# One pass for the gates of six sorted head pairs in an attention and mixture-of-experts layer

**Trace summary.** How to read it: one execution, slowest core, us unless ns; L and a number is a source line. 1 busy time by engine, 2 the same in 40 slices (tenths; PEclk the granted TensorE clock), 3 DMA queues, 4 the chain that set the end, 5 groups by cost and what they waited for, 6 DMA issues and landing times.

```text
span 513.8 us, 11045 instructions; the slowest of 8 cores (505.0 to 513.8 us)
## 1 busy us (share of the span) xinstructions
PE 480.2 (93%) x3538; PEld 404.7 (79%) x3538; DVE 339.6 (66%) x647; ACT 284.6 (55%) x513; POOL 113.8 (22%) x103
## 2 busy tenths in 40 slices
PE   4699968997899998999999999999999999999995
PEld 4578856895788987889897888788887888788784
DVE  3467565798486986869766242567667667667664
ACT  2447533844547756477577645555555555555542
POOL 4064304003004003040015022222222222222200
PEclk8789987999799999999999999999999999999999
DMA  8723030020111001002002002111112121111002
GB/s 199 214 72 95 10 81 6 3 73 6 32 47 43 1 3 47 3 1 66 19 3 83 22 22 61 41 45 59 42 44 61 41 46 58 44 48 35 1 1 82
DMA packets 14583, 23.90 MB, mean 47 GB/s; under 512 B 2880, under 2 KB 7104, under 8 KB 14528
## 3 DMA queue, kind: packets, MB, share of 16 engines
q1 hardware_dynamic: 13952, 22.03, 14.8%
q10 hardware_dynamic: 576, 1.17, 0.9%
HBM read 20.04 MB, written 1.05 MB: 41 GB/s over the span
## 4 chain that ended last, share of the span: by engine, by line
PE 82%; DVE 5%; issue 4%; DMA 3%; ACT 3%; SPq 1%; DVEq 0%; ACTq 0%
PE ps L606 22%; PE ps L608 21%; PE ps L607 21%; PE ps L678 5%; PE ps L756 3%; PE ps L708 2%; PE ps L733 2%; PE ps L741 2%; DMA sw<-in_sort 2%; DMA xb<-in_x 1%; SPq L485 1%; PE ps L723 1%; PE ps L794 1%; DVE stats L1039 1%; ACT kv L902 1%
## 5 line engine op out<-in xcount | busy, mean ns | idle before, releaser
L999 ACT ACTIVATE slots_l<-ps,consts 128x512 f32<-128x512 f32 x80 | 55.0, 688 | 93.8 <-PE ps L608 92.9
L591 POOL TENSOR_TENSOR mixed_l<-rows_x,mixed_h 128x512 fp32r<-128x512 f32 x40 | 51.9, 1300 | 171.8 <-ACT mixed_h L990 171.8
L1255 DVE TENSOR_TENSOR slots_l<-slots_l 128x512 f32<-128x512 f32 x64 | 44.5, 696 | 54.8 <-ACT slots_l L999 54.8
L1261 DVE TENSOR_TENSOR wl<-slots_l,wh 128x512 fp32r<-128x512 f32 x80 | 54.8, 685 | 30.0 <-ACT wh L1010 29.9
L606 PE MATMUL ps<-wh,mixed_h 128*128 128x512 f32 x160 | 63.1, 394 | 2.0 <-DVE wl L1261 1.9
L902 ACT ACTIVATE kv<-ps 64x256 f32<-64x256 f32 (+1 forms) x72 | 39.7, 619 | 42.6 <-PE ps L608 42.5
L606 PE MATMUL ps<-xh,mixed_h 128*128 128x512 f32 x160 | 62.8, 392 | 0.0
L608 PE MATMUL ps<-wh,mixed_l 128*128 128x512 f32 x160 | 62.5, 391 | 0.0
L607 PE MATMUL ps<-wl,mixed_h 128*128 128x512 f32 x160 | 62.5, 391 | 0.0
L608 PE MATMUL ps<-xh,mixed_l 128*128 128x512 f32 x160 | 62.5, 391 | 0.0
L607 PE MATMUL ps<-xl,mixed_h 128*128 128x512 f32 x160 | 62.3, 389 | 0.0
(11 more groups left out here) (153 smaller groups left out, 970.8 us busy)
## 6 DMA issues: line engine op xcount, KB each, us to landing
rows_x<-in_block_w SPq DMA_DIRECT2D x40, 256.0 KB, 2.6
wst<-in_pair_w SPq DMA_DIRECT2D x8, 512.0 KB, 4.4
rows_x<-slots_l SPq DMA_DIRECT2D x32, 64.0 KB
slots_l<-in_x SPq DMA_DIRECT2D x2, 512.0 KB, 13.3
acc<-in_own SPq DMA_DIRECT2D x1, 1024.0 KB, 15.2
out<-acc SPq DMA_DIRECT2D x4, 256.0 KB, 2.7
xb<-in_pair_w SPq DMA_DIRECT2D x2, 384.0 KB, 3.1
consts<-in_consts ACTq DMA_DIRECT2D x1, 566.0 KB, 13.5
```

What stands on the lines that cost most here:

```text
L591: nc.gpsimd.tensor_tensor(ffn_l[:, k % SLOTS, :], stage[:, k % SLOTS, :], ffn_h[:, k % SLOTS, :].bitcast(F32), ALU.subtract).then_inc(bloc ...
L999: nc.scalar.activation(hid[:, n % 2, :], psum("h", k, t), ACT.Silu, bias=bias[:, k:k + 1]).then_inc(*free_of(("h", k, t)))
L1255: nc.vector.tensor_tensor(src, src, cwb[:, r % 2, t * FT:(t + 1) * FT], ALU.mult).then_inc(hid_scaled, 1)
L1261: nc.vector.tensor_tensor(gw[:, n % 2, :], hid[:, n % 2, :], gh[:, n % 2, :].bitcast(F32), ALU.subtract).then_inc(g_ready, 1)
```

**Timings so far.**

| | before |
|---|---|
| median of 3 runs (lowest to highest) | 513.14 us (510.58 to 513.31) |
| the profiled execution's own time | 515.37 us |
| its span on the slowest core, core 7 | 513.8 us |
| TensorE busy | 480.2 us, 93% |
| VectorE busy | 339.6 us, 66% |
| ScalarE busy | 284.6 us, 55% |
| GpSimd busy | 113.8 us, 22% |
| TensorE's share of the chain that ended last | 82% |
| HBM read | 20.04 MB |

**Computes.**

```python
bq = _bucketed(sq...); bk = _bucketed(sk...); bv = _bucketed(sv...)   # 64 buckets of 32 tokens
feats = jnp.concatenate([bq.sum(2), bk.sum(2)], axis=-1)              # bucket sums of queries and keys
R = relu(einsum('bud,bdv->buv', feats, sort_w))
R = softmax(R, axis=-1)                                               # the gate
bk_r = einsum('buv,bvtd->butd', R, bk)
bv_r = einsum('buv,bvtd->butd', R, bv)
dots2 = einsum('buie,buje->buij', bq, concat([bk_r, bk])) * dh ** -0.5
sink_out = einsum('buij,buje->buie', softmax(dots2), concat([bv_r, bv]))
```

**Patch.** All six sorted pairs' gates are now computed in one pass. The host packs the feature weights of the six pairs in one table (128 x 3072 floats) and the sort weights in another (128 x 768), and both are loaded once, ahead of the core's own rows. One set of 24 products makes the features, 24 products the logits with four heads on 128 partitions, one chain of vector steps the gates, and three 128 x 128 transpositions turn them. The tables and the chain's buffers lie in the memory of `mixed_h`, unused until the first mixing. The steps in stages 3 and 5, and the second ones in stage 2, are gone.

```diff
+DUOS = len(SINKS) // 2
+FEAT_W = len(SINKS) * DC * 2 * P
+SORT_W = 2 * len(SINKS) * 2 * BUCKETS
...
-          ("feat", 2), ("op", 0, 1), ("pv", 0, 0), ("logits", 0), ("op", 0, 2), ("norm", 5), ("logit", 2), ("pv", 0, 3), ("logits", 1), ("op", 0, 0),
-          ("lds", 3), ("ldp", 3), ("gate", 2), ("turnl", 0), ("op", 0, 3), ("feat", 3), ("splitw", 2), ("v2", 1, 0), ("s", 1, 0), ("v2", 1, 1), ("s", 1, 1),
+          ("feat",), ("op", 0, 1), ("pv", 0, 0), ("logits", 0), ("op", 0, 2), ("norm", 5), ("logit",), ("pv", 0, 3), ("logits", 1), ("op", 0, 0),
+          ("ldp", 3), ("gate",), ("turnl", 0), ("op", 0, 3), ("splitw", 2), ("v2", 1, 0), ("s", 1, 0), ("v2", 1, 1), ("s", 1, 1),
...
-            s += [m[0][0], m[1][0], m[0][1], m[2][0], m[1][1], m[0][2], m[0][3], ("kv", p, 0, 0), ("rt", 2), ("logit", 3), ("lds", 4), m[2][1], m[3][0],
-                  m[1][2], m[1][3], ("kv", p, 0, 1), ("gate", 3), m[3][1], m[2][2], m[2][3], ("kv", p, 1, 0), m[3][2], m[3][3], ("rt", 3),
+            s += [m[0][0], m[1][0], m[0][1], m[2][0], m[1][1], m[0][2], m[0][3], ("kv", p, 0, 0), ("rt",), m[2][1], m[3][0],
+                  m[1][2], m[1][3], ("kv", p, 0, 1), m[3][1], m[2][2], m[2][3], ("kv", p, 1, 0), m[3][2], m[3][3],
...
-            turns = {n: [("feat", n), ("logit", n), ("gate", n), ("rt", n)] for n in (p + 1, p + 2)} if p + 1 < PAIRS else {}
-            feat, logit, gate, rt = ([[turns[n][i]] for n in turns] or [[], []] for i in range(4))
-            more = [("lds", p + 2)] if turns else []
-            after = [("lds", p + 3)] if p + 3 < PAIRS else []
-            first = [[("w", k) for k in range(SLOTS)[at:at + SLOTS // 2]] if p + 1 == PAIRS else [] for at in (0, SLOTS // 2)]
-            s += [m[0][0], m[1][0], m[0][1], ("kv", p, 0, 0), *feat[0], m[0][2], m[0][3], m[1][1], ("kv", p, 0, 1), m[1][2], m[1][3],
-                  *logit[0], *more, ("kv", p, 1, 0), *gate[0], ("kv", p, 1, 1), ("q", p, 0), *rt[0], ("pt", prev, 0), ("sorted", p, 0), *feat[1],
-                  ("pt", prev, 1), *([("ldf", p + 4)] if p + 4 < PAIRS else []), ("pv", prev, 0), ("pv", prev, 1), ("sorted", p, 1), *logit[1], *after, *([("b2",)] if p + 1 == PAIRS else []),
-                  ("pv", prev, 2), ("pv", prev, 3), *gate[1], ("sorted", p, 2), *first[0], ("op", prev, 0), ("op", prev, 1), *rt[1],
-                  ("sorted", p, 3), ("op", prev, 2), ("splitwo", p)]
-        s += [("ldf", 5)] if p == 2 else []
+            s += [m[0][0], m[1][0], m[0][1], ("kv", p, 0, 0), m[0][2], m[0][3], m[1][1], ("kv", p, 0, 1), m[1][2], m[1][3],
+                  ("kv", p, 1, 0), ("kv", p, 1, 1), ("q", p, 0), ("pt", prev, 0), ("sorted", p, 0), ("pt", prev, 1), ("pv", prev, 0), ("pv", prev, 1),
+                  ("sorted", p, 1), *([("b2",)] if p + 1 == PAIRS else []), ("pv", prev, 2), ("pv", prev, 3), ("sorted", p, 2), *first[0],
+                  ("op", prev, 0), ("op", prev, 1), ("sorted", p, 3), ("op", prev, 2), ("splitwo", p)]
...
+        featw = beneath("featw", [P, FEAT_W]).rearrange("p (n c a d) -> p n c a d", n=len(SINKS), c=DC, a=2)
+        with ExitStack() as under:
+            under.enter_context(nc.sbuf_tensor("past_featw", [P, FEAT_W], F32))
+            gating = beneath("gating", [P, SORT_W + DUOS * (2 * P + BUCKETS + 3)])
+        sw = gating[:, 0:SORT_W].rearrange("p (s n a v) -> p s n a v", s=2, a=2, v=BUCKETS)
+        at = SORT_W
+        feat = gating[:, at:at + DUOS * P].rearrange("p (n a u) -> p n a u", a=2, u=OWN_B)
+        at += DUOS * P
+        gate = gating[:, at:at + DUOS * P].rearrange("p (g r v) -> p g r v", r=2, v=BUCKETS)
+        at += DUOS * P
+        gl = gating[:, at:at + DUOS * BUCKETS].rearrange("p (g v) -> p g v", v=BUCKETS)
+        at += DUOS * BUCKETS
+        gmax, gsum, ginv = (gating[:, at + i * DUOS:at + (i + 1) * DUOS] for i in range(3))
...
+        rt = sb("rt", [P, DUOS, P])
...
-            load_sort(LOCAL_PAIRS)
+            sp.dma_start(featw.rearrange("p n c a d -> p (n c a d)"), a["feat_w"]).then_inc(featw_in, 16)
+            for s in range(2):
+                sp.dma_start(sw[half(s), s].rearrange("p n a v -> p (n a v)"), a["sort"][half(s)]).then_inc(sw_in, 16)
             sp.dma_start(acc[:], a["own"].rearrange("(n p) d -> p n d", p=P)).then_inc(own_in, 16)
             for i in range(OWN_TILES):
                 regroup(i)
             load_pair(2)
-            load_features(LOCAL_PAIRS + 1)
...
-                if (g, c) == (0, 0):
-                    wait_evicted(pe, "rt", p)
-                    wait_evicted(pe, "rt", p + 1)
+                if (p, g, c) == (LOCAL_PAIRS, 0, 0):
+                    wait_evicted(pe, "rt")
                     pe.wait_ge(rows_in, 2 * 16 * TILES)
                 to = [psum("mix", p, g, c, r).rearrange("p (a t x) -> p t a x", a=2, t=GROUP) for r in range(2)]
                 for j in range(GROUP):
-                    last = [pe.matmul(to[r][:, j], rows_x[half(r), GROUP * g + j, c::DC], rt[half(r)].rearrange("p a s u -> p (a s u)"),
+                    last = [pe.matmul(to[r][:, j], rows_x[half(r), GROUP * g + j, c::DC], rt[half(r), p // 2 - 1],
...
+            def features():
+
+                wait_free("feat")
+                pe.wait_ge(featw_in, 16)
                 pe.wait_ge(sums_step, 3)
-                for at in range(2):
-                    for c in range(DC):
-                        for s in range(2):
-
-                            cols = c * QKV + (s * DH, P + 3 * s * DH)[at]
-                            last = pe.matmul(psum("feat", p)[half(s), at * OWN_B:(at + 1) * OWN_B], weights[:, cols:cols + DH],
-                                             xs[:, c, :], start=c == 0, stop=c == DC - 1)
-                full(last, "feat", p)
-
-            def sort_logits(p):
-                wait_free("logit", p)
-                wait_evicted(pe, "feat", p)
-                pe.wait_ge(sw_in, 32 * (p - LOCAL_PAIRS + 1))
-                for at in range(2):
-                    last = pe.matmul(psum("logit", p)[0:OWN_B, 0:2 * BUCKETS], feat[:, at, :],
-                                     sw[:, at].rearrange("p s v -> p (s v)"), start=at == 0, stop=at == 1)
-                full(last, "logit", p)
-
-            def turn_gate(p):
-                wait_free("rt", p)
-                pe.wait_ge(gate_step, GATE_STEPS * nth["gate", p])
-                for s in range(2):
-                    last = pe.transpose(psum("rt", p)[:, s * OWN_B:(s + 1) * OWN_B], gate[:, s].rearrange("u r v -> u (r v)"),
-                                        ident[0:OWN_B, 0:OWN_B])
-                full(last, "rt", p)
+                for n in range(len(SINKS)):
+                    for at in range(2):
+                        to = psum("feat")[:, (2 * n + at) * OWN_B:(2 * n + at + 1) * OWN_B]
+                        for c in range(DC):
+                            last = pe.matmul(to, featw[:, n, c, at], xs[:, c, :], start=c == 0, stop=c == DC - 1)
+                full(last, "feat")
+
+            def sort_logits():
+
+                wait_free("logit")
+                wait_evicted(pe, "feat")
+                pe.wait_ge(sw_in, 32)
+                pe.wait_ge(sort_zeroed, 1)
+                for g in range(DUOS):
+                    for k in range(4):
+                        n, s = 2 * g + k // 2, k % 2
+                        for at in range(2):
+                            last = pe.matmul(psum("logit")[k * OWN_B:(k + 1) * OWN_B, g * BUCKETS:(g + 1) * BUCKETS], feat[:, n, at, :],
+                                             sw[:, s, n, at], start=at == 0, stop=at == 1)
+                full(last, "logit")
+
+            def turn_gate():
+                wait_free("rt")
+                pe.wait_ge(gate_step, GATE_STEPS)
+                for g in range(DUOS):
+                    last = pe.transpose(psum("rt")[:, g * P:(g + 1) * P], gate[:, g].rearrange("p r v -> p (r v)"), ident)
+                full(last, "rt")
...
+            def gate_exps():
+                act.wait_ge(gate_step, 2)
+                nc.scalar.activation(gl, gl, ACT.Exp).then_inc(gate_exp, 1)
...
+            def features():
+                wait_full(dve, "feat")
+                nc.vector.tensor_copy(feat.rearrange("p n a u -> p (n a u)"), psum("feat")[:, 0:DUOS * P]).then_inc(*free_of(("feat",)))
+
+            def sort_logits():
+
+                wait_full(dve, "logit")
+                nc.vector.tensor_scalar(gl, psum("logit")[:, 0:DUOS * BUCKETS].rearrange("p (g v) -> p g v", v=BUCKETS),
+                                        0.0, None, ALU.max).then_inc(*free_of(("logit",)))
+
+            def gates():
+
+                wide = [P, DUOS, BUCKETS]
+                wait_evicted(dve, "logit")
+                nc.vector.tensor_reduce(gmax, gl, AX.X, ALU.max).then_inc(gate_step, 1)
+                dve.wait_ge(gate_step, 1)
+                nc.vector.tensor_tensor(gl, gl, gmax.unsqueeze(2).to_broadcast(wide), ALU.subtract).then_inc(gate_step, 1)
+                dve.wait_ge(gate_exp, 1)
```

(112 more changed lines are left out.)

**Predicted.** TensorE was taken to bound the kernel where the change acts. Waits 11.5, products 5 and clock 6 sum to 22.5 us; less 2.5 us for VectorE, this gave 493 us, 8 times in 10 between 487 and 501 us.

**Effect.** New time over old: 0.9734, so faster.

The changed kernel takes 499.22 us (median of 4 runs, 497.51 to 500.50) against 513.22 us of the kernel before: a ratio of 0.9734, with a 95% interval of 0.9687 to 0.9781. It is 14.0 us faster. The forecast was 493 us, with 487 to 501 us as its range.

A forecast was written before the change was run, and what follows sets the result against it.

The forecast's parts named there:

- TensorE sets the pace, and its waits for gates and sort weights, 11.5 us, go: Where the change acts, TensorE is 93% busy; its waits, 7.5 us for gates and 4.0 us for sort weights, should go.
- The one pass needs some 4.5 us of products in place of 9.2 us: Features, logits and transpositions on TensorE: 9.2 us for six sets, about 4.5 us in one pass, saving some 5 us.
- 6 us of half clock come back: TensorE's products run slow behind its waits in stage 2 and from 128 us; without the waits 6 us return.
- The two dips that the forecast counted: Slow clock on TensorE: 3.4 us behind the waits of stage 2, 2.5 us from 128 us behind a 3.13 us wait.
- VectorE takes back 2.5 us in stage 2, through the softmax of pair 1 and the copies of keys: Stage 2: VectorE's softmax of pair 1 and key copies come nearer to setting the pace; 2.5 us taken off the gain.
- The tables might hold up the first pair: 1.97 MB of tables ahead of the own rows, about 10 us, might delay GpSimd's residual sum; time then near 517 us.
- two mis-sized terms, products and clock: Two parts of the forecast gain on TensorE: 5 us from fewer products and 6 us from clock regained behind waits.

**Why the prediction was right on the time, and where a step of it failed.**

The main cause of the gain is that the gate steps left stages 3 and 5, and with them TensorE's waits for their results: these stages became 9.5 and 5.4 us shorter (medians of eight cores), 14.9 us, against 14.0 us of the whole kernel. Delaying the turning of the gates in the kernel before, with every product kept, brought 6.3 us of it: these are the waits and the clock behind them. The rest is products that the stages no longer make, 5.5 us from start to start, some 1.3 us by which the products beside them stood further apart, and 1.9 us of waits. Stage 2, which now makes all the gates, gave nothing.

Step by step:

- *TensorE sets the pace, and its waits for gates and sort weights, 11.5 us, go.* Right. Before, it waited 7.5 us for gates and 4.0 us for one load on the profiled core; after the change it waits for neither.
- *The one pass needs some 4.5 us of products in place of 9.2 us.* This is the first step that failed. It priced a record that loads 128 columns of weights at the 0.04 us of a record that loads 64, so 48 records at 2 us; they took 5.4 us where the clock stayed full and up to 7.6 us. A record takes 112 ns at full clock and 213 ns at half. With logits and transpositions the pass costs 6.8 to 9.0 us, so little was saved on the gates' own products over the whole kernel; they were moved from stages 3 and 5 into stage 2. With the features of one pair only, copied for the other five, the kernel took 491.67 us, 7.5 us less: more than the 6.2 us between forecast and measurement. About half of it is the loading itself and about half the clock, which the next step has.
- *6 us of half clock come back.* Only partly. The two dips that the forecast counted, behind the waits for the sort weights and for the gates, are gone from the profiled core. But the block of feature products made a new one: the clock fell to half in or behind it on all eight cores, for 10.2 us on the slowest. From 40 to 200 us the clock was at half for 10.2 us before and 8.5 us after (medians of the cores; 17.1 and 10.2 us on the slowest). As the records stand 213 ns apart at half clock and 112 ns at full, such a stretch loses about half its length; by this estimate some 1 us came back on the median core and 3.5 us on the slowest, not 6 us. With the same products in six places among others the clock stayed full there and the kernel took 495.04 us, 4.2 us less (2.9 us by the mean span of all cores).
- *VectorE takes back 2.5 us in stage 2, through the softmax of pair 1 and the copies of keys.* The size fits: three new waits on VectorE, 3.3 us on the profiled core. The cause fits in part. The copies of keys are 1.8 us of it; the other 1.5 us is a wait for the router logits' copy, which stands on VectorE right behind the gate's own chain. That chain took 5.5 us, from the maximum to the last product, in place of 3.9 us for one pair before. Putting the copy ahead of the chain was not tried.
- *The tables might hold up the first pair.* They did not. The table of feature weights landed 18.4 us after its issue at 5.5 us, long before its use at 53.8 us, and GpSimd began the residual sum at 34.9 us (35.8 us before).

So the time fell inside the range because the range had room for two mis-sized terms, products and clock. The forecast's gain of 20 us was 14 us.

The price of the record with 128 columns could have been had from what a weight load costs. The Trainium skill, page "TensorE: Matmul & The Clock Gate", section "LDWEIGHTS (loading the stationary operand)", says that a load takes its number of columns over 1.2 per nanosecond; that makes an estimate of 107 ns for 128 columns, and the trace agrees with 112 ns at full clock, though not with the 213 ns at half. The page "TensorEngine Tiling (Array Packing)" of the Trainium skill, section "Key Properties", says that different tiles can load weights and multiply in parallel. The changed kernel with each feature product split into two of 64 columns agrees: a pair of them takes 58 ns.

**What to carry to other kernels.**

The feature products move 32 columns each, and what they cost went by their weight loads. So price such products by the columns that they load and by whether two loads go side by side: 96 records of 64 columns took 2.99 us where 48 of 128 columns took 5.4 to 7.6 us. When work is gathered from many places into one block, ask what the block does to the clock: here a TensorE that was busy throughout did not keep it, and the same products spread among dense ones did. Read a gain stage by stage on all cores; here the stages that lost the work gained 14.9 us, and the stage that received it gave nothing although two waits left it. Where the aim is to save waits, a later place for the step that waits is worth a trial by itself: that alone made stages 3 and 5 shorter by 6.3 us.

**What was not expected of the hardware.**

TensorE's clock fell from 2.4 to 1.2 GHz in a stretch in which it had no idle time at all. Before it fell, TensorE ran records of 32 moved columns, 112 ns apart. With records of 64 loaded columns in pairs 58 ns apart, or with the wide ones in groups of eight among other products, it stayed at 2.4 GHz in that stretch on all eight cores. The Trainium skill, page "TensorE: Matmul & The Clock Gate", section "Why this matters for your kernels", advises to avoid idle gaps between bursts of products; there was no such gap here, and the measurement decides. What exactly is counted as activity was not tried.

Sort logits in four groups of 32 partitions ran 48 records in 0.93 us, 19 ns each on the mean, with 64 moved columns apiece. The forecast had 1.9 us for them.
